# A gated delta rule kernel on one core: the chunk inverse by 64-token halves instead of 128-token chunks

## The chip, the core and the metric

The kernel runs on one core of a Trainium2 chip. The metric is the device time of one launch in microseconds (us). The engines meant below are TensorE (PE, with its weight loads as PEld), VectorE (DVE), ScalarE (ACT), GpSimd (POOL) and SyncE (SP), which here only issues DMAs.

## The reference

A layer with gated linear attention, followed by layer norm, a linear layer and a second layer norm, on x of 2 batches x 1024 tokens x 256 channels, all float32. The part that the change touches is the delta rule, for 32 value heads of 128 channels (two of them share one of 16 key heads):

```
state = state * exp(g_t)
kv_mem = einsum(state, k_t);  delta = (v_t - kv_mem) * b_t
state = state + outer(k_t, delta);  out = einsum(state, q_t)
```

Ahead of it stand the projections of q, k, v and z, a causal convolution of four taps and silu; behind it an RMS norm, a gate by silu(z) and the output projection.

## The kernel before

The tokens are cut into 8 chunks of P = 128. An item is one key head in one chunk, with U = 4 units (2 batches x 2 value heads); there are 16 x 8 = 128 items. In a chunk the rule becomes a triangular system: with M the strictly triangular 128x128 matrix of decayed key products of a unit, the corrections of all 128 tokens are inverse(I + M) times a right hand side. The kernel builds the inverse in two levels. GpSimd solves the eight 16x16 diagonal blocks of each unit, 32 lanes at once (`tl`), and DMAs put the small inverses on the diagonal of `tu` (plane 0 and its transpose in plane 1). TensorE then needs the part of M outside these blocks, `moff`, which GpSimd masks out of `mp`; N = the product of `moff` and `tu` vanishes in its eighth power, and the inverse follows from a series: `n1` (the product), `n1t` (its transpose), `n2` (its square), then v1 = tu - N tu, v2 = v1 + N^2 v1, v2 = v1 + N^2 v2 and `ufin` = v1 + N^2 v2. Each of the products is a group of four 128x128x128 matmuls, one for each unit, through the helper `units`.

The work is a software pipeline written out by hand. One turn of the loop, `body(t, ...)`, handles item t + 3 (m1: projections, convolution, decay and `mp`), item t + 2 (mb: the 16x16 solve on GpSimd and its DMAs), item t + 1 (m2: n1, n1t, n2) and item t (m3: the rest of the series, `dl`, y, output and state). Each engine runs its part of the turn strictly in the order of the code, with semaphores between the engines; four turns make a lap of the ring buffers. The order on each engine is thus a list fixed by hand.

Names that the text below uses. On PE: `project` (k, q, v0, v1 and z), ks and qs (keys and queries times the state), ot, qkt, vt (transposes), y = `ufin` times `dl`, py and up (what y gives to the output and to the state), kk (key products), wo (output projection). On DVE: `conv` (12 steps of the convolution), `silu2`, `dl`, the output sum `os`, the state update, then tq, rec, bp, wk, kd and last `mp`; behind `mp` it scales `os` by `rstd` from GpSimd and adds the output projection to `acc`. On SP, the chain of DMAs behind `mp`: m_rows (to DRAM), from_lanes (the solved blocks of the item before), lanes (the diagonal blocks back in), eight `tu` (the solved blocks to their places), gr (log decays of a later item).

## Time and profile before

| what | value |
|---|---|
| median of 3 runs | 2673.05 us (2671.72 to 2673.64) |
| the profiled execution, its own time | 2669.36 us |
| its span, first to last instruction | 2667.3 us |
| busy share PE, PEld | 97%, 89% |
| busy share DVE, POOL, ACT | 89%, 71%, 56% |
| mean granted TensorE clock | 0.993 |

PE is the engine whose matmuls fill the span; PEld is its weight loads, which overlap the matmuls. A row of the timeline gives start, busy time and a count of records merged; the busy time of merged PE records runs past the start of the next group, since matmuls are pipelined, so the pitch of a group is taken from start to start. One float32 matmul with accumulation leaves two records, a float32 transpose one. One turn of the loop is the distance between two starts of the same group.

### The profile page before, as it was taken

The numbers are of one execution on the slowest core, as the hardware profiler recorded it, in microseconds if no ns is written. First come the engines' busy times: TensorE is split into PE (matmuls) and PEld (weight loads), VectorE is DVE, ScalarE is ACT, GpSimd is POOL, SyncE is SP. The second block draws the span as 40 slices with busy tenths as digits, with TensorE's granted clock in tenths as the row PEclk, the third lists the DMA queues.
The fourth block names the chain that finished last, engine by engine and source line by source line (L and its number), as shares of the span: only waits on it lengthen the run. The fifth ranks groups of instructions, "written<-read, shape, count | busy, mean of one in ns | idle before, by whom it ended". The sixth has DMA issues, their size and how long they took to land.

```text
span 2667.3 us, 64664 instructions
## 1 busy us (share of the span) xinstructions
PE 2597.2 (97%) x17218; PEld 2368.2 (89%) x17218; DVE 2373.3 (89%) x5722; ACT 1499.8 (56%) x5081; POOL 1901.7 (71%) x4695
## 2 busy tenths in 40 slices
PE   4899999999999999999999999999999999999996
PEld 3799999999999999999999999999999999999995
DVE  3799999899998998999999999899999998999988
ACT  2455555555556555555555555655555555555562
POOL 0777777777777777777777777777777777777774
PEclk9899999999999999999999999999999999999998
DMA  3111121111111111111212112111111111111111
GB/s 123 45 44 37 39 48 40 43 41 43 39 40 44 41 47 32 41 46 40 48 35 49 35 40 48 35 49 39 45 37 37 48 40 43 41 47 36 40 43 38
DMA packets 323417, 116.54 MB, mean 44 GB/s; under 512 B 223864, under 2 KB 301512, under 8 KB 323144
## 3 DMA queue, kind: packets, MB, share of 16 engines
q1 hardware_dynamic: 318792, 99.44, 16.0%
q10 hardware_dynamic: 4608, 16.91, 2.1%
q8 instruction: 6, 0.10, 0.0%
q14 instruction: 11, 0.09, 0.0%
HBM read 71.35 MB, written 44.90 MB: 44 GB/s over the span
## 4 chain that ended last, share of the span: by engine, by line
PE 96%; DVE 2%; DMA 1%; issue 1%; POOL 1%; ACT 0%; SPq 0%; POOLq 0%; DVEq 0%; ACTq 0%
PE bank L322 40%; PE bank L328 17%; PE bank L334 8%; PE bank L389 8%; PE bank L458 8%; PE bank L430 4%; PE bank L419 2%; PE bank L413 2%; PE bank L450 2%; PE bank L425 2%; PE bank L295 1%; DMA nw<-normw 0%; DVE acc L824 0%; DVE stats L809 0%; POOL prod L902 0%
## 5 line engine op out<-in xcount | busy, mean ns | idle before, releaser
L902 POOL TENSOR_TENSOR prod<-lanes,tl 32x14 f32<-32x14 f32 (+6 forms) x1820 | 554.2, 305 | 142.5
L906 POOL TENSOR_TENSOR tl<-tl,prod 32x14 f32<-32x14 f32 (+6 forms) x1820 | 470.6, 259 | 142.6
L328 PE MATMUL bank<-xw,wh 128*128 (+1 forms) x2096 | 509.2, 385 | 4.9 <-DVE mp L775 2.6
L322 PEld LDWEIGHTS bank<-v,n 128*128 128x128 f32 x3072 | 381.9, 191 | 76.1 <-DVE v L717 37.8
L328 PEld LDWEIGHTS bank<-xw,wh 128*128 128x128 f32 x2096 | 379.6, 191 | 56.9 <-DVE mp L775 3.4
L322 PE MATMUL bank<-v,n 128*128 128x128 f32 x3072 | 427.0, 282 | 0.0
L694 DVE SCALAR_TENSOR_TENSOR ckq<-bank,wh,ckq 128x256 f32<-128x256 f32 x786 | 364.7, 477 | 11.6 <-ACT ckq L526 2.0
L694 DVE SCALAR_TENSOR_TENSOR cv<-bank,wh,cv 128x256 f32<-128x256 f32 x786 | 341.9, 476 | 10.8 <-ACT cv L526 6.1
L892 POOL TENSOR_TENSOR tl<-lanes,cst 32x256 f32<-32x256 f32 x130 | 109.0, 838 | 234.9 <-DMA lanes<-m_rows 234.9
L334 PE MATMUL bank<-state,kq 128*128 128x256 f32 x1024 | 262.9, 379 | 0.0
L874 POOL TENSOR_TENSOR moff<-mp,cst 128x512 f32<-128x512 f32 x130 | 211.1, 1624 | 65.0 <-DVE mp L775 65.0
L869 POOL TENSOR_TENSOR gm<-gr,cst 128x512 f32<-128x512 f32 x131 | 166.7, 1273 | 116.3 <-ACT dec L593 62.1
L389 PE MATMUL bank<-xw,wh 128*128 (+1 forms) x1048 | 248.1, 378 | 0.7 <-DVE ckq L694 0.7
L458 PE MATMUL bank<-wo,og 128*128 128x256 f32 x1032 | 243.9, 379 | 0.9 <-DVE og L786 0.9
L526 ACT ACTIVATE ckq<-bank,wh 128x256 f32<-128x256 f32 x262 | 124.3, 474 | 213.1 <-PE bank L328 213.1
L775 DVE SCALAR_TENSOR_TENSOR mp<-bank,bp,dec 128x256 f32<-128x256 f32 x524 | 217.2, 477 | 14.8 <-ACT dec L593 2.3
L579 ACT ACTIVATE junk<-os 128x128 f32<-128x128 f32 x512 | 152.0, 298 | 133.1 <-DVE os L743 133.1
L552 ACT ACTIVATE os<-bank,si 128x128 f32<-128x128 f32 x512 | 146.4, 369 | 142.3 <-PE bank L334 142.3
L531 ACT ACTIVATE n<-bank 128x512 f32<-128x512 f32 x258 | 153.1, 593 | 123.4 <-PE bank L322 123.4
L458 PEld LDWEIGHTS bank<-wo,og 128*128 128x128 f32 x1032 | 196.0, 190 | 27.8 <-issue 1.1
L389 PEld LDWEIGHTS bank<-xw,wh 128*128 128x128 f32 x1048 | 187.6, 189 | 23.4 <-DVE ckq L694 1.5
L526 ACT ACTIVATE cv<-bank,wh 128x256 f32<-128x256 f32 x262 | 124.1, 475 | 148.5 <-PE bank L328 148.5
(127 smaller groups left out, 5738.1 us busy)
## 6 DMA issues: line engine op xcount, KB each, us to landing
gr<-g_rows SPq DMA_DIRECT2D x132, 256.0 KB, 3.2
m_rows<-mp SPq DMA_DIRECT2D x130, 256.0 KB, 2.3
tu<-from_lanes SPq DMA_DIRECT2D x1032, 8.0 KB, 1.8
wh<-wall ACTq DMA_DIRECT2D x16, 776.0 KB, 4.2
...
wo<-wout ACTq DMA_DIRECT2D x16, 256.0 KB, 2.8
...
```

The source lines that it names most:

```text
L322: last = nc.tensor.matmul(bank(g, U, P)[:, u], left(u), right(u), start=True, stop=True)
L328: last = nc.tensor.matmul(bank(g, NB, WIN), w[:, n, k, :], xw[:, cx, k, :, :], start=k == 0, stop=k == KT - 1)
L334: last = nc.tensor.matmul(bank(g, NB, 2 * P)[:, b], kq[:, r3, b, n, :], state[:, b].rearrange("p v d -> p (v d)"), start=True, stop=True)
L389: last = nc.tensor.matmul(zb[:, v], w[:, 4 + v, k, :], xw[:, cx, k, :, TAPS - 1:WIN], start=k == 0, stop=k == KT - 1)
L458: last = nc.tensor.matmul(bank(22, NB, HID)[:, b], og[:, NV * b + v], wo[:, v, :], start=v == 0, stop=v == NV - 1)
L526: nc.scalar.activation(dst, bank(g, NB, WIN)[:, :, 0:P], ACT.Copy, scale=taps[:, TAPS * n:TAPS * n + 1]).then_inc(a_tap, 1)
L694: nc.vector.scalar_tensor_tensor(dst, bank(g, NB, WIN)[:, :, i:i + P], taps[:, TAPS * n + i:TAPS * n + i + 1], dst, ALU.mult, ALU.add).the ...
L775: nc.vector.scalar_tensor_tensor(mp[:, r1, u], bank(20, 4, P)[:, 2 * (u // NV):2 * (u // NV) + 2], bp[:, u:u + 1], bc(dec[:, u], 1, 2), AL ...
L869: nc.gpsimd.tensor_tensor(gm[:], gr[:, (r + 1) % 2].rearrange("p (u i) -> p u i", u=U), bc(never, 1, U), ALU.add).then_inc(g_gm, 1)
L874: nc.gpsimd.tensor_tensor(moff[:, eb_], mp[:, rb, :, 0, :], bc(off, 1, U), ALU.mult).then_inc(g_off, 1)
L902: nc.gpsimd.tensor_tensor(part, bc(lanes[:, j, j + 1:], 2, j), bc(tl[:, 0, j, 0:j], 1, n), ALU.mult).then_inc(g_step, 1)
L906: nc.gpsimd.tensor_tensor(tl[:, 0, j + 1:, 0:j], tl[:, 0, j + 1:, 0:j], part, ALU.subtract).then_inc(g_step, 1)
```

## The change

Each unit's 128x128 triangle is now handled as two 64x64 triangles (tokens 0 to 63 and 64 to 127) and one 64x64 square that links them. HB is 64; `tu` keeps only 64 columns for each partition, with a third plane that holds two identities. The pair of triangles sits in the upper left and lower right quarter of TensorE's array: the new helper `tiles` issues, for each unit, one 64x64x64 matmul on partitions 0 to 63 and one on 64 to 127. Inside a half N vanishes in its fourth power, so the series is shorter: `nn` holds -N and its transpose (group n), one group gives N^2-type products (sq), one addition on DVE gives `vn`, and one group more (x) gives the two inverses, with a transposed copy of the first. The lower left quarter is then two products of 64x64, w = the square of `mp` times the first inverse, and xo = that times the second, stored by ScalarE into `uf`, which takes the place of `ufin`. In `uf` the upper triangle's quarter stays zero from a memset at the start.

`moff` and its mask are gone: the 16x16 diagonal blocks of `mp` are set to zero in place by eight DMAs for each item, behind m_rows, from a block of zeros in the constants. On ScalarE the three copies of n1, n1t and n2 (512 columns each) give way to nn (512 columns), one of 512 columns on 64 partitions (both outer planes of `uf`), and three of 256 columns on 64 partitions. On DVE four additions of 512 columns become one. Further, qkt moves ahead of up and kk ahead of vt on PE, the squares of qkt ahead of those of `os` on ScalarE, tq ahead of the state update on DVE, and nkr and nk to the head of the turn on GpSimd.

```
-        moff = sb("moff", [P, 2, U, P])
-        tu = sb("tu", [P, 2, 2, U, P])
-        ufin = sb("ufin", [P, U, P])
+        tu = sb("tu", [P, 2, 3, U, HB])
+        uf = sb("uf", [P, U, 3 * HB])
...
-        n1, n1t, n2 = (sb(n, [P, U, P]) for n in ("n1", "n1t", "n2"))
-        v1, v2 = sb("v1", [P, U, P]), sb("v2", [P, U, P])
+        nn = sb("nn", [P, 2, U, HB])
+        vn = sb("vn", [P, 2, U, HB])
+        wx = sb("wx", [P, U, HB])
...
                     for p in range(NBLK):
-                        sp.dma_start(tu[BLK * p:BLK * (p + 1), rt, :, :, BLK * p:BLK * (p + 1)],
+                        at = BLK * p % HB
+                        sp.dma_start(tu[BLK * p:BLK * (p + 1), rt, 0:2, :, at:at + BLK],
                                      from_lanes[p].rearrange("h u a b -> a (h u) b")).then_inc(blocks_out, 16)
+                if steady or mb >= 0:
+
+                    wait(sp, zeroed, zeroed_m)
+                    for p in range(NBLK):
+                        own = slice(BLK * p, BLK * (p + 1))
+                        sp.dma_start(mp[own, rb, :, 0, own],
+                                     cst[own, C_ZERO:C_ZERO + U * BLK].rearrange("a (u b) -> a u b", u=U)).then_inc(zeroed, 16)
...
-                if do3:
-                    pe.wait_ge(a_nt, m3 + 1)
-                    units(0, p_v1m, lambda u: n1[:, u], lambda u: tu[:, r3 % 2, 1, u])
+                halves = (slice(0, HB), slice(HB, P))
+
+                def tiles(g, done, *products):
+
+                    for u in range(U):
+                        for n, left, right in products:
+                            for h in halves:
+                                last = nc.tensor.matmul(ps[g % 8][h, HB * (U * n + u):HB * (U * n + u + 1)],
+                                                        left(u, h), right(u, h), start=True, stop=True)
+                    last.then_inc(done, 1)
...
 
+                    pe.wait_ge(in_x, 16)
+                    pe.wait_ge(d_vn, m3 + 1)
                     pe.wait_ge(d_kd, m1)
-                    pe.wait_ge(a_n2, m3 + 1)
-                    pe.wait_ge(d_v1, m3 + 1)
-                    units(1, p_v2m, lambda u: n2[:, u], lambda u: v1[:, u])
+                    top = halves[0]
+                    for u in range(U):
+                        for h in halves:
+                            nc.tensor.matmul(ps[1][h, HB * u:HB * (u + 1)], vn[h, 1, u], vn[h, 0, u], start=True, stop=True)
+                        last = nc.tensor.matmul(ps[1][top, HB * (U + u):HB * (U + u + 1)], vn[top, 0, u], vn[top, 1, u],
+                                                start=True, stop=True)
+                    last.then_inc(p_x, 1)
+
+                    times_state(7, 1, p_qs)
 
                     to_channels(m3)
 
-                    times_state(7, 1, p_qs)
-
-                    pe.wait_ge(d_v2, m3 + 1)
-                    pe.wait_ge(a_vt, U * m1)
-                    units(3, p_v3m, lambda u: n2[:, u], lambda u: v2[:, u])
-
-                wait(pe, d_v2, m3 + 1)
+                    pe.wait_ge(in_x, 16)
+                    pe.wait_ge(a_xt, m3 + 1)
+                    pe.wait_ge(d_acc, m3 + 1)
+                    for u in range(U):
+                        last = nc.tensor.matmul(ps[6][HB:P, HB * u:HB * (u + 1)], mp[0:HB, r3, u, 0, HB:P], uf[0:HB, u, P:P + HB],
+                                                start=True, stop=True)
+                    last.then_inc(p_w, 1)
+
+                if do3:
+                    pe.wait_ge(a_xt, m3 + 1)
+                    pe.wait_ge(a_xl, m3 + 1)
                 project(9, 2, p_v0)
                 pe.wait_ge(d_cvk, m1 + 1)
                 project(10, 3, p_v1)
                 if do3:
 
-                    pe.wait_ge(d_acc, m3 + 1)
-                    pe.wait_ge(d_v3, m3 + 1)
-                    units(6, p_v4m, lambda u: n2[:, u], lambda u: v2[:, u])
+                    pe.wait_ge(in_x, 16)
+                    pe.wait_ge(a_w, m3 + 1)
+                    pe.wait_ge(a_xl, m3 + 1)
+                    for u in range(U):
+                        last = nc.tensor.matmul(ps[6][0:HB, HB * (U + u):HB * (U + u + 1)], wx[HB:P, u], uf[HB:P, u, HB:P],
+                                                start=True, stop=True)
+                    last.then_inc(p_xo, 1)
 
...
-                    units(11, p_y, lambda u: ufin[:, u], lambda u: dl[:, u])
+                    pe.wait_ge(a_xo, m3 + 1)
+                    pe.wait_ge(a_vt, U * m1)
+                    pe.wait_ge(blocks_out, 16 * NBLK * (m2 + 1))
+                    pe.wait_ge(zeroed, 16 * NBLK * (m2 + 1))
+                    units(11, p_y, lambda u: uf[:, u, 0:P], lambda u: dl[:, u])
 
                 if do2:
-                    pe.wait_ge(blocks_out, 16 * NBLK * (m2 + 1))
-                    pe.wait_ge(g_off, m2 + 1)
-                    units(13, p_n, lambda u: moff[:, e2, u], lambda u: tu[:, e2, 0, u])
+                    pe.wait_ge(in_x, 16)
+                    if not steady:
+                        pe.wait_ge(blocks_out, 16 * NBLK * (m2 + 1))
+                        pe.wait_ge(zeroed, 16 * NBLK * (m2 + 1))
+                    tiles(13, p_n, (0, lambda u, h: mp[h, r2, u, 0, h], lambda u, h: tu[h, e2, 0, u]),
+                          (1, lambda u, h: tu[h, e2, 0, u], lambda u, h: mp[h, r2, u, 0, h]))
...
+                    wait(pe, d_og, m3 + 1)
                     pe.wait_ge(a_n, m2 + 1)
-                    pe.wait_ge(a_nt, m2 + 1)
-                    units(21, p_n2, lambda u: n1t[:, u], lambda u: n1[:, u])
+                    tiles(16, p_sq, (0, lambda u, h: nn[h, 0, u], lambda u, h: tu[h, e2, 1, u]),
+                          (1, lambda u, h: nn[h, 1, u], lambda u, h: nn[h, 0, u]))
...
                 if do3:
+                    copy(uf[top, :, HB:P], by_unit(part(6, top, 1, 2)), p_xo, a_xo, m3)
                     act.wait_ge(d_og, m3 + 1)
                 act.wait_ge(p_z, m1 + 1)
...
                         act.dma_start(wh[:], wall[loop[0] + 1]).then_inc(in_w, 16)
...
+                    dve.wait_ge(p_sq, m3 + 1)
+                    nc.vector.tensor_tensor(vn[:].rearrange("p n u c -> p (n u c)"),
+                                            tu[:, r3 % 2, 1:3].rearrange("p n u c -> p (n u c)"), bank(16), ALU.add).then_inc(d_vn, 1)
+                conv((0, 1))
                 nc.vector.tensor_tensor(si[:, r1], sc[:, m1], sc[:, m1], ALU.max).then_inc(d_si, 1)
-                if do3:
-                    dve.wait_ge(p_v1m, m3 + 1)
-                    nc.vector.tensor_tensor(v1[:], tu[:, r3 % 2, 1], bank(0, U, P), ALU.subtract).then_inc(d_v1, 1)
-                conv((0, 1), (0, 2), (0, 3), (1, 1))
-                if do3:
-                    dve.wait_ge(p_v2m, m3 + 1)
-                    dve.wait_ge(d_v1, m3 + 1)
-                    nc.vector.tensor_tensor(v2[:], v1[:], bank(1, U, P), ALU.add).then_inc(d_v2, 1)
...
-                    wait(pool, p_nt, mb - 1)
-                    nc.gpsimd.tensor_tensor(moff[:, eb_], mp[:, rb, :, 0, :], bc(off, 1, U), ALU.mult).then_inc(g_off, 1)
```

PE, second turn of a lap, before: the groups from the second state product to y; `v,n` are N^2 times v1 or v2, `cst,os` is ot, 262 columns are `project`.

```order
L322 MATMUL bank<-v,n 128x128 [waits dve_v1,act_n2,dve_kd]
L322 MATMUL bank<-v,n 128x128 x3
L450 MATMUL bank<-cst,os 128x128 [waits dve_on]
L450 MATMUL bank<-cst,os 128x128 x3
L334 MATMUL bank<-state,kq 128x256 x2
L322 MATMUL bank<-v,n 128x128 [waits act_vt,dve_v2]
L322 MATMUL bank<-v,n 128x128 x3
L328 MATMUL bank<-xw,wh 128x262 [waits dve_v2]
L328 MATMUL bank<-xw,wh 128x262
...
L328 MATMUL bank<-xw,wh 128x262 [waits dve_cvk]
...
L322 MATMUL bank<-v,n 128x128 [waits dve_v3,dve_acc]
```

The same stretch now: `vn` is the group x (twelve small matmuls), `uf,mp` is w, `uf,wx` is xo.

```order
L385 MATMUL bank<-vn 64x64 [waits dve_kd,dve_vn,in_x]
L385 MATMUL bank<-vn 64x64
L386 MATMUL bank<-vn 64x64
...
L344 MATMUL bank<-state,kq 128x256 x2
L487 MATMUL bank<-cst,os 128x128 [waits dve_on]
...
L398 MATMUL bank<-uf,mp 64x64 [waits dve_acc,act_xt,in_x]
L398 MATMUL bank<-uf,mp 64x64 x3
L338 MATMUL bank<-xw,wh 128x262 [waits act_xl,act_xt]
...
L338 MATMUL bank<-xw,wh 128x262 [waits dve_cvk]
...
L414 MATMUL bank<-uf,wx 64x64 [waits act_xl,act_w,in_x]
L414 MATMUL bank<-uf,wx 64x64 x3
```

The three groups of four large matmuls in this stretch have become three groups of small ones (twelve, four and four), ot stands behind qs instead of ahead of it; v0 waits for both copies out of bank 1 (act_xl, act_xt), and w for the first of them.

PE, the same turn, from y on, before; `tu,moff` is N, `cst,n` its transpose.

```order
L322 MATMUL bank<-dl,ufin 128x128 [waits dve_u,dve_dl]
L322 MATMUL bank<-dl,ufin 128x128 x3
...
L322 MATMUL bank<-tu,moff 128x128 [waits pool_off,blocks_out]
L322 MATMUL bank<-tu,moff 128x128 x3
L322 MATMUL bank<-ys,mp 128x128 [waits act_y]
L322 MATMUL bank<-ys,mp 128x128 x3
L322 MATMUL bank<-ys,kd 128x128 [waits act_o1]
```

And now, where `tu,mp` and `mp,tu` are the sixteen matmuls of group n.

```order
L430 REGISTER_ALU [waits act_vt,act_xo,dve_dl]
L332 MATMUL bank<-dl,uf 128x128 [waits zeroed,blocks_out]
L332 MATMUL bank<-dl,uf 128x128 x3
L356 MATMUL bank<-tu,mp 64x64 [waits in_x]
...
L356 MATMUL bank<-mp,tu 64x64 x2
...
L332 MATMUL bank<-ys,mp 128x128 [waits act_y]
L332 MATMUL bank<-ys,mp 128x128 x3
L449 MATMUL bank<-cst,kq 128x128 [waits dve_kq,dve_cv0]
```

The wait for the blocks' DMAs has moved from group n to y, ahead of it, and y waits as well for the DMAs of zeros and for ScalarE's last copy into `uf`.

DVE, from the output sum to the head of the next turn, before.

```order
L701 SCALAR_TENSOR_TENSOR vch<-vch,cv 128x512 [waits act_thv,pe_vt]
L743 TENSOR_TENSOR os<-os,bank 128x512 [waits act_o1,pe_py]
L747 SCALAR_TENSOR_TENSOR state<-state,si,bank 128x128 [waits pe_up]
L747 SCALAR_TENSOR_TENSOR state<-state,si,bank 128x128 x3
L750 SCALAR_TENSOR_TENSOR eq<-tq,si 128x4
L754 SCALAR_TENSOR_TENSOR var<-sso,eq 128x4 [waits act_sso,dve_eq]
...
L757 SCALAR_TENSOR_TENSOR tq<-ss,eps 128x4 [waits act_ss]
...
L768 TENSOR_TENSOR kd<-bank,wk 128x512 [waits pe_qkt,dve_wk]
L775 SCALAR_TENSOR_TENSOR mp<-bank,bp,dec 128x256 [waits act_dec,pe_kk]
...
L780 TENSOR_TENSOR os<-os,rstd 128x512 [waits pool_rstd]
```

And now.

```order
L740 SCALAR_TENSOR_TENSOR cv<-bank,wh,cv 128x2x128 [waits dve_tap_v1]
L779 TENSOR_TENSOR os<-os,bank 128x512 [waits act_o1,pe_py]
L780 SCALAR_TENSOR_TENSOR eq<-tq,si 128x4
L747 SCALAR_TENSOR_TENSOR vch<-vch,cv 128x512 [waits act_thv,pe_vt]
...
L786 SCALAR_TENSOR_TENSOR tq<-ss,eps 128x4 [waits act_ss]
L791 SCALAR_TENSOR_TENSOR state<-state,si,bank 128x128 [waits pe_up]
...
L805 SCALAR_TENSOR_TENSOR var<-sso,eq 128x4 [waits act_sso,dve_eq]
L808 TENSOR_TENSOR kd<-bank,wk 128x512 [waits pe_qkt,dve_wk]
L815 SCALAR_TENSOR_TENSOR mp<-bank,bp,dec 128x256 [waits act_dec,pe_kk]
...
L820 TENSOR_TENSOR os<-os,rstd 128x512 [waits pool_rstd]
...
L757 TENSOR_TENSOR vn<-tu,bank 128x512 [waits pe_sq]
```

tq no longer waits behind the state update, the output sum waits for py ahead of silu of v, and the first instruction of the next turn is the addition that gives `vn`.

## Rows read from the trace of the kernel before

**Rows 1.** The page, busy time of each engine.
```profile
PE 2597.2 (97%) x17218; PEld 2368.2 (89%) x17218; DVE 2373.3 (89%) x5722; ACT 1499.8 (56%) x5081; POOL 1901.7 (71%) x4695
```

**Rows 2.** Two turns by windows; columns as the heading row says.
```profile
core 0: us, PE busy (x) PEld busy (x) DVE busy (x) ACT busy (x) POOL busy (x), PEclk, DMA share, GB/s
1300.06:1319.78 19.72, 19.72 (x134) 18.02 (x132) 17.87 (x44) 11.48 (x40) 14.51 (x36) 1.00 0.15 35
sum 39.41, PE 39.41 PEld 36.03 DVE 35.73 ACT 22.88 POOL 29.04; mean PE 19.70 PEld 18.01 DVE 17.86 ACT 11.44 POOL 14.52
```

**Rows 3.** Timeline of PE in one turn: start, busy, group, records.
```profile
1304.53 1.13 PE L322 MATMUL bank<-v,n 128*128 128x128 f32 x8
1305.50 0.60 PE L450 MATMUL bank<-cst,os 128*128 128x128 f32 x4
...
1306.86 1.16 PE L322 MATMUL bank<-v,n 128*128 128x128 f32 x8
1307.85 1.94 PE L328 MATMUL bank<-xw,wh 128*128 x8
1309.63 1.05 PE L322 MATMUL bank<-v,n 128*128 128x128 f32 x8
1310.52 1.89 PE L389 MATMUL bank<-xw,wh 128*128 x8
1312.25 1.05 PE L322 MATMUL bank<-dl,ufin 128*128 128x128 f32 x8
1313.14 1.06 PE L322 MATMUL bank<-tu,moff 128*128 128x128 f32 x8
1314.03 1.12 PE L322 MATMUL bank<-ys,mp 128*128 128x128 f32 x8
...
1315.88 0.60 PE L413 MATMUL bank<-cst,n 128*128 128x128 f32 x4
1316.31 0.60 PE L419 MATMUL bank<-cst,kq 128*128 128x128 f32 x4
```

**Rows 4.** The preamble on PE: line 295 alone, then the timeline.
```profile
L295 PEld LDWEIGHTS bank<-wabs,xw x64: 289/333/338, 14.9 to 28.3; 128*128 128x128 f32 x64
L295 PE MATMUL bank<-wabs,xw x64: 421/421/447, 14.9 to 28.4; 128*128 128x64 f32 x64
```
```profile
43.99 2.08 PE L302 MATMUL bank<-mp,cst 128*128 128x512 f32 x2 [15.20 <-DVE mp L660]
45.86 1.91 PE L304 MATMUL bank<-cst,mp 128*128 128x128 f32 x8
47.56 1.08 PE L306 MATMUL bank<-mp,cst 128*128 128x512 f32 x2
48.48 1.02 PE L307 MATMUL bank<-mp,cst 128*128 128x512 f32 x2
```

**Rows 5.** Timeline of DVE in the same turn.
```profile
1301.93 0.68 DVE L780 TENSOR_TENSOR os<-os,rstd 128x512 f32<-128x512 f32 x1
1302.53 0.68 DVE L792 TENSOR_TENSOR acc<-acc,bank 128x512 f32 x1
...
1316.08 1.13 DVE L747 SCALAR_TENSOR_TENSOR state<-state,si,bank 128x128 f32<-128x128 f32 x4
...
1318.32 0.26 DVE L757 SCALAR_TENSOR_TENSOR tq<-ss,eps 128x4 f32<-128x4 f32 x1 [0.79 <-ACT junk L585]
...
1321.62 0.68 DVE L780 TENSOR_TENSOR os<-os,rstd 128x512 f32<-128x512 f32 x1
```

**Rows 6.** Timeline of SP's DMA issues, and the page's time to landing.
```profile
1302.04 0.39 SPq L248 DMA_DIRECT2D m_rows<-mp  x1
...
1305.32 3.63 SPq L267 DMA_DIRECT2D tu<-from_lanes  x8
1309.44 0.36 SPq L222 DMA_DIRECT2D gr<-g_rows  x1
1321.73 0.39 SPq L248 DMA_DIRECT2D m_rows<-mp  x1
```
```profile
gr<-g_rows SPq DMA_DIRECT2D x132, 256.0 KB, 3.2
tu<-from_lanes SPq DMA_DIRECT2D x1032, 8.0 KB, 1.8
```

**Rows 7.** Timeline of POOL: the head of a turn, the solve's ends.
```profile
1302.09 1.65 POOL L874 TENSOR_TENSOR moff<-mp,cst 128x512 f32<-128x512 f32 x1 [0.50 <-DVE mp L775]
...
1306.45 0.84 POOL L892 TENSOR_TENSOR tl<-lanes,cst 32x256 f32<-32x256 f32 x1 [1.76 <-DMA lanes<-m_rows]
...
1318.52 1.00 POOL L915 TENSOR_TENSOR rstd<-var,mhalf 128x4 f32<-128x4 f32 x1
```

More of the change, by code:

```diff
@@ L28 @@
 NBLK = P // BLK
+HB = P // 2
 LANES = NBLK * U
@@ L62, in build @@
         ident, le, gt = cst[:, C_ID:C_ID + P], cst[:, C_LE:C_LE + P], cst[:, C_GT:C_GT + P]
-        ones, off = cst[:, C_ONE:C_ONE + P], cst[:, C_OFF:C_OFF + P]
+        ones = cst[:, C_ONE:C_ONE + P]
         never = cst[:, C_NEG:C_NEG + P]
@@ L405, in body @@
                     units(14, p_py, lambda u: mp[:, r3, u, 1, :], lambda u: ys[:, u])
-                    pe.wait_ge(a_o1, 4 * (m3 + 1))
-                    units(15, p_up, lambda u: kd[:, r3, u], lambda u: ys[:, u])
-                if do2:
-                    wait(pe, d_og, m3 + 1)
-                    pe.wait_ge(a_n, m2 + 1)
-                    for u in range(U):
-                        last = nc.tensor.transpose(bank(16, U, P)[:, u], n1[:, u], ident)
-                    last.then_inc(p_nt, 1)
                 pe.wait_ge(d_cv0, m1 + 1)
@@ L420, in body @@
                 last.then_inc(p_qkt, 1)
+                if do3:
+                    pe.wait_ge(a_o1, 4 * (m3 + 1))
+                    units(15, p_up, lambda u: kd[:, r3, u], lambda u: ys[:, u])
+                pe.wait_ge(d_z, m1 + 1)
+                for b in range(NB):
+                    last = nc.tensor.matmul(bank(20, NB, 2 * P)[:, b], kq[:, r1, b, 0, :],
+                                            kq[:, r1, b].rearrange("p n i -> p (n i)"), start=True, stop=True)
+                last.then_inc(p_kk, 1)
                 pe.wait_ge(d_v, m1 + 1)
@@ L426, in body @@
                 last.then_inc(p_vt, 1)
-                pe.wait_ge(d_z, m1 + 1)
-                for b in range(NB):
-                    last = nc.tensor.matmul(bank(20, NB, 2 * P)[:, b], kq[:, r1, b, 0, :],
-                                            kq[:, r1, b].rearrange("p n i -> p (n i)"), start=True, stop=True)
-                last.then_inc(p_kk, 1)
                 if do3:
@@ L572, in body @@
                         act.dma_start(wh[:], wall[loop[0] + 1]).then_inc(in_w, 16)
-                if do2:
-                    copy(n1, 13, p_n, a_n, m2)
+                act.wait_ge(p_qkt, m1 + 1)
+                wait(act, d_tq, m1)
+                for n in range(2 * NB):
+                    nc.scalar.activation(junk[:, n], bank(17, 4, P)[:, n], ACT.Square,
+                                         accum_out=ss[:, n:n + 1]).then_inc(a_ss, 1)
                 if do3:
@@ L580, in body @@
                                              accum_out=sso[:, u:u + 1]).then_inc(a_sso, 1)
-                act.wait_ge(p_qkt, m1 + 1)
-                wait(act, d_tq, m1)
-                for n in range(2 * NB):
-                    nc.scalar.activation(junk[:, n], bank(17, 4, P)[:, n], ACT.Square,
-                                         accum_out=ss[:, n:n + 1]).then_inc(a_ss, 1)
-                if do2:
-                    copy(n1t, 16, p_nt, a_nt, m2)
                 act.wait_ge(g_gm, m1 + 1)
@@ L613, in _ @@
             nc.vector.memset(os_[:], 0.0).then_inc(d_on, 1)
-            nc.vector.memset(tu[:], 0.0)
+            nc.vector.memset(tu[:, :, 0:2], 0.0)
+            nc.vector.memset(uf[:], 0.0)
             nc.vector.memset(half[:], 0.5)
@@ L617, in _ @@
             nc.vector.memset(eps[:], L2_EPS)
+            dve.wait_ge(in_c, 16 * 5)
+            for e in range(2):
+                for h in (slice(0, HB), slice(HB, P)):
+                    nc.vector.tensor_copy(tu[h, e, 2], bc(ident[h, h], 1, U))
             nc.vector.memset(sc[:, ITEMS:], 0.0).then_inc(pre, 1)
-            dve.wait_ge(in_c, 16 * 5)
             dve.wait_ge(pre_p, 1)
@@ L863, in body @@
                 r1, rb, r3 = (r + AHEAD) % RING, (r + 2) % RING, r
-                eb_ = (r + 2) % 2
+                if steady or mb >= 0:
+                    pool.wait_ge(d_tq, mb + 1)
+                    nc.gpsimd.tensor_tensor(nkr[:], tq[:, rb, 0:NB], half[:, 0:NB], ALU.pow).then_inc(g_nkr, 1)
+                    pool.wait_ge(g_nkr, mb + 1)
+                    wait(pool, a_vt, U * mb)
+                    nc.gpsimd.tensor_tensor(by_batch(nk[:]), bc(nkr[:], 2, NV), by_batch(si[:, rb, 5, :]), ALU.mult).then_inc(g_nk, 1)
                 pool.wait_ge(rows_in, 16 * (m1 + 1))
```

97 lines of the change are left out of this document (49 added, 48 removed).

## The prediction

> **What bounds the kernel now.** I read the page's busy times first: PE 97%, DVE and PEld 89% each [rows 1]. The windows over one turn say the same more sharply: the turn lasts 19.72 us and PE is busy for 19.72 us of it at a granted clock of 1.00 (the level of 2.4 GHz), DVE for 17.87, POOL for 14.51, ACT for 11.48 [rows 2]. In PE's timeline each group starts where the one before it leaves off [rows 3]. So PE's own list of matmuls sets the turn, and whatever shortens that list shortens the turn until DVE or a chain of waits takes over. The sum is made against the profiled execution, 2669.36 us by its own time. With 128 turns of 19.70 us (mean of two windows, [rows 2]) the loop is 2521.6 us; the rest, preamble, first turns and final layers, is 147.8 us, and I leave it as it is, since the few memsets and copies added there replace a larger memset. The timed median stands 3.7 us above the profiled execution.
>
> **What leaves PE.** Pitches from start to start [rows 3]: N with the masked matrix 0.89 us (1313.14 to 1314.03, eight records, so 111 ns each), N^2 times v1 0.97 us, N^2 times v2 0.99 and 0.89 us, the transpose of n1 0.43 us. The groups N tu and N squared have the same form as the first of these, so 0.89 us each. Together 4 x 0.89 + 0.97 + 0.99 + 0.43 = 5.95 us. What stays on PE is 19.70 - 5.95 = 13.75 us; reordering qkt, up, kk and vt changes no cost by itself.
>
> **What comes to PE.** 52 small matmuls a turn (n 16, sq 16, x 12, w 4, xo 4), each two records as all float32 products here: 104 records against the 52 that go. So everything hangs on what one 64x64x64 record costs, which no row shows. The nearest rows are in the preamble [rows 4]: 64 records with 64 moving columns and 128 columns of weights in 14.9 to 28.4 us, 13.5 / 63 = 214 ns each. Eight records with 128 moving columns take 1.70 us behind them, 213 ns each. Both run at about half pace: the pair of 512 columns from 43.99 takes 1.87 us against 0.92 us for such a pair from 47.56 on. So halving the moving columns alone gained nothing: the loading of 128 columns of weights is then as long as the streaming of 128 columns. At full pace both are the 111 ns of rows 3. Here both sizes are halved, which gives 55 ns a record if both scale. Upper bound: neither helps, 111 ns. Lower bound: the two quarters of a pair also work side by side, 28 ns for the records that have a partner. With partners for n, sq and two of three in x, the time is that of 64 streamed records: n and sq 16 each, x 16 (its top quarter has two products to the other's one), w and xo 8 each: 64 x 0.055 = 3.5 us. Without partners 104 x 0.055 = 5.7 us. At the upper bound 11.5 us.
>
> A second unknown is the change between full and quarter matmuls, ten times a turn (five small groups). A group's busy time runs 1.06 - 0.89 = 0.17 us past the next start [rows 3]; if the array must empty at each change, that overlap is lost, 10 x 0.17 = 1.7 us, and with one weight load of 0.11 us no longer hidden, 10 x 0.28 = 2.8 us. If nothing is emptied it is 0. The row that it is nearest to would be none, so I take half of the overlap, 0.085 x 10 = 0.85 us, because weight loads of the next group need not wait for results, and keep 0 and 2.8 for the range.
>
> By the Trainium skill (TensorEngine Tiling, Key Properties) tiles can load weights and multiply in parallel, but changing the tiling mode drains TensorE. Taken at its word the second half makes this 17.25 + 1.7 to 2.8, which is the rival on switches below; no row here shows either half.
>
> PE's turn is then 13.75 + 3.5 + 0.85 = 18.1 us.
>
> **The other engines, and what is next.** DVE loses three net additions of 512 columns at a pitch of 0.60 us (1301.93 to 1302.53, [rows 5]): 17.87 - 1.8 = 16.1 us of work, below PE's. POOL loses the mask, 1.65 us [rows 7]; it is not awaited in steady state, so this is worth nothing directly. ACT trades three copies of 512 columns for two such and three of 256; at 11.48 us it has room.
>
> Two chains come near, though. **The DMA chain.** `mp` ends at 1301.93 + 0.08; call it X = 1302.0. The eight tu DMAs are issued from 1305.32 to 1308.95, the last lands about 1.8 us after its issue at 1308.5, so at X + 8.3 [rows 6]. Before, group n waits for that at X + 11.1 [rows 3], cover 2.8 us. Now y waits for it, ahead of n. Behind y stand y 0.89, n 0.9 (paired), py 0.93 us (half of py and up, 1314.03 to 1315.88); then DVE adds the output sum (0.60), eq, silu of v (0.26 + 0.60), tq to the end of `mp` (1318.32 to 1321.62, so 3.3, [rows 5]), state 1.1 and var 0.2: X to X is 8.3 + 2.7 + 6.1 + 0.3 for handing over (my guess for four hand-overs), 17.4 us. This is a floor: 2375 us. It bites for a turn below 17.4 only, so at 18.1 it costs nothing, but every drain inside n lengthens it too. **The rstd chain.** POOL's solve starts at X + 4.45 and rstd ends at 1319.52, X + 17.5 [rows 7]; `mp`'s successor on DVE (os times rstd, behind which `acc`, `vn` and thus group x queue) waits for it. In a turn of 19.7 us it has 2.1 us of cover, at 18.1 still 0.5, at 17.5 none. The eight zero DMAs at 3.63 / 8 = 0.45 us of issue take 3.6 us of SP, behind tu, so X + 6.95 to X + 10.6; gr behind them then lands at X + 10.6 + 3.2 = X + 13.8, ahead of its use at X + 17.5; SP was idle from 1309.8 to 1321.7 [rows 6]. They hide as long as the turn is above some 15 us. The ScalarE copies that w, v0 and xo wait for lie behind at least 1.36 us of qs and ot (for w and v0) or 1.78 us of v0 and v1 (for xo) [rows 3], against 0.5 to 1.0 us of copying: hidden.
>
> **The sum.** 128 x 18.1 + 147.8 = 2464.6 us against 2669.4: a gain of 205 us, 7.7%. Added to the medians' level this is some 2465 to 2470.
>
> **The rivals.** (1) The forecast: quarters side by side, changes of mode cheap (0.15 to 1.35 us a turn): turns of 17.4 to 18.6, 2375 to 2530 us, chance 0.45. For it: nothing in the list of a pair depends on the other quarter, and the unit order leaves a partner next to every product of n and sq. (2) Half of the gain: either no overlap of the quarters but free changes (13.75 + 5.7 = 19.45 us, 2637 us), or overlap with the pipeline emptied (17.25 + 1.7 = 18.95 us, 2573 us): 2530 to 2660 us, chance 0.27. (3) No change: 0.04. (4) Slower, by the emptying of the array at ten changes a turn, with records of 55 ns one after the other: 13.75 + 5.7 + 1.7 = 21.15 us, 2855 us; with overlap and the full 2.8 us it is 20.05 us, 2714 us. It decides from 0.25 us of switching a turn without overlap and from 2.45 us with it. Against it: group changes between full matmuls cost nothing visible today [rows 3]. Chance 0.21. (5) A fixed cost per record near 111 ns: 13.75 + 11.5 = 25.25 us, 3380 us. Chance 0.03; the preamble's 214 ns is explained by its 128 columns of weights.
>
> **How the numbers follow.** A measurement of this kernel can tell about 0.2% from no change. Faster 0.45 + 0.27 = 0.72, same 0.04, slower 0.24. The likeliest is (1), at its middle value 2465. Its own range is 2375 to 2530. The range for 8 in 10 runs from the floor of the DMA chain, 2375, to the overlap case with all of the switching, 2710; left out are most of (4), (5) and a turn below 17.4.
>
> **What the changed profile would show.** If right: a turn of 17.4 to 18.6 us; small groups n and sq of 32 records each at a pitch of 0.9 to 1.1 us, x near 1.0, w and xo near 0.5; PE busy nearly throughout; DVE busy over 88% of the turn. Pitch of n near 1.8 us says the quarters take turns. A gap of 0.1 to 0.3 us ahead of and behind each small group says the array empties. PE idle ahead of y with tu's DMA as releaser would show the DMA chain, PE idle ahead of x with DVE's `vn` as releaser the rstd chain. The prediction fails if a record costs more than 55 ns without a partner, or if the chain through ScalarE's copies, which I count as hidden, ends later than its cover.

## The result, and the profile after

The changed kernel takes 2629.04 us (median of 4 runs, 2628.45 to 2629.96) against 2672.39 us (2669.84 to 2673.64): a ratio of 0.9839, interval 0.9822 to 0.9856. It is 43 us faster where 205 were forecast. The profiled execution took 2629.19 us with a span of 2627.1; its row of busy times answers to [rows 1]:

```profile
PE 2535.3 (97%) x23918; PEld 2125.7 (81%) x23918; DVE 2197.2 (84%) x5343; ACT 1550.4 (59%) x5335; POOL 1692.0 (64%) x4565
```

PE is still at 97%, with 6,700 more records. One turn by windows, for [rows 2]:

```profile
core 0: us, PE busy (x) PEld busy (x) DVE busy (x) ACT busy (x) POOL busy (x), PEclk, DMA share, GB/s
1300.01:1319.33 19.32, 19.21 (x185) 16.11 (x185) 16.41 (x41) 11.85 (x41) 12.95 (x36) 1.00 0.18 37
```

The turn went from 19.70 to 19.35 us (19.32 and 19.37 in two windows). Single turns vary a little; the mean of 118 turns, from the sixth start of `si` on DVE to the 124th, went from 19.69 to 19.38 us. 128 x 0.31 = 40 us is the whole gain between the two profiled executions (2669.36 and 2629.19 us), so the fixed rest, 149 us in both, did not move. PE is busy for 0.1 us less than the turn, which [rows 2] did not show. PE's timeline over this turn, for [rows 3]: start, busy, group, records.

```profile
1301.09 2.04 PE L338 MATMUL bank<-xw,wh 128*128 x8
1303.03 1.13 PE L344 MATMUL bank<-state,kq 128*128 128x256 f32 x4
1304.27 0.33 PE L385 MATMUL bank<-vn 64*64 64x64 f32 x4
...
1305.31 1.13 PE L344 MATMUL bank<-state,kq 128*128 128x256 f32 x4
1306.28 0.60 PE L487 MATMUL bank<-cst,os 128*128 128x128 f32 x4
1306.81 0.67 PE L398 MATMUL bank<-uf,mp 64*64 64x64 f32 x8
1307.41 2.04 PE L338 MATMUL bank<-xw,wh 128*128 x8
1309.38 0.68 PE L414 MATMUL bank<-uf,wx 64*64 64x64 f32 x8
1309.99 2.00 PE L422 MATMUL bank<-xw,wh 128*128 x8
1311.82 1.05 PE L332 MATMUL bank<-dl,uf 128*128 128x128 f32 x8
1312.80 0.33 PE L356 MATMUL bank<-tu,mp 64*64 64x64 f32 x4
1312.97 0.28 PE L356 MATMUL bank<-mp,tu 64*64 64x64 f32 x4
1313.08 0.28 PE L356 MATMUL bank<-tu,mp 64*64 64x64 f32 x4
...
1313.88 1.16 PE L332 MATMUL bank<-ys,mp 128*128 128x128 f32 x8
...
1315.31 1.06 PE L332 MATMUL bank<-ys,kd 128*128 128x128 f32 x8
1316.20 1.03 PE L458 MATMUL bank<-kq 128*128 128x256 f32 x4
```

Inside group n four records follow each other every 0.117 us (1312.97 to 1313.08 and so on), 29 ns a record: two quarters at work side by side (a run below tests this). The x group has no wait in it either, but it starts late: the four records of `state,kq` ahead of it take 1.24 us from 1303.03 to 1304.27, the four behind it 0.97 us from 1305.31 to 1306.28. The reader should then look for what x waits for, and on DVE finds this, for [rows 5]:

```profile
1301.34 1.63 DVE L820 TENSOR_TENSOR os<-os,rstd 128x512 f32<-128x512 f32 x1
1302.89 0.68 DVE L832 TENSOR_TENSOR acc<-acc,bank 128x512 f32 x1
1303.49 0.68 DVE L757 TENSOR_TENSOR vn<-tu,bank 128x512 f32<-128x512 f32 x1
...
1304.48 0.17 DVE L760 TENSOR_TENSOR si<-sc 128x28 f32 x1
...
1315.08 0.69 DVE L779 TENSOR_TENSOR os<-os,bank 128x512 f32<-128x512 f32 x1 [1.28 <-PE bank L332]
```

The output times rstd takes 1.63 us instead of the 0.68 us of [rows 5]. POOL at that time, for [rows 7]:

```profile
1299.22 1.02 POOL L954 TENSOR_TENSOR rstd<-var,mhalf 128x4 f32<-128x4 f32 x1 [0.77 <-DVE var L805]
1300.21 0.69 POOL L909 TENSOR_TENSOR nkr<-tq,half 128x2 f32<-128x2 f32 x1
1300.98 0.20 POOL L912 TENSOR_TENSOR nk<-nkr,si 128x4 f32<-128x4 f32 x1
1301.15 1.27 POOL L916 TENSOR_TENSOR gm<-gr,cst 128x512 f32<-128x512 f32 x1
```

rstd ends 1.1 us before DVE wants it; `gm` starts 0.2 us ahead of the slow DVE instruction, ends at 1302.42, and DVE's ends 0.55 us later, as though it had hardly begun until then. Both read and write SBUF only. In the kernel before, the same `gm` ran 1.6 us ahead of the output times rstd and ended before it began (1301.93, [rows 5]):

```profile
1300.32 1.27 POOL L869 TENSOR_TENSOR gm<-gr,cst 128x512 f32<-128x512 f32 x1 [0.51 <-ACT dec L593]
```

SP, for [rows 6]:

```profile
1304.78 3.63 SPq L269 DMA_DIRECT2D tu<-from_lanes  x8
1308.46 5.13 SPq L276 DMA_DIRECT2D mp<-cst  x8
```

### The profile page after: what moved, and what is told of

Read it like the earlier page. It is cut to its first block, busy times and chain, and to the rows that moved or that the text cites. A ratio compares the mean times of both kernels' runs of the same rounds, so it can differ in the third digit from the quotient of the medians.

```text
span 2627.1 us, 78626 instructions
## 1 busy us (share of the span) xinstructions
PE 2535.3 (97%) x23918; PEld 2125.7 (81%) x23918; DVE 2197.2 (84%) x5343; ACT 1550.4 (59%) x5335; POOL 1692.0 (64%) x4565
## 4 chain that ended last, share of the span: by engine, by line
PE 89%; DMA 4%; DVE 3%; issue 2%; ACT 1%; POOL 0%; SPq 0%; ACTq 0%; POOLq 0%; DVEq 0%
PE bank L338 19%; PE bank L332 12%; PE bank L344 10%; PE bank L422 10%; PE bank L356 10%; PE bank L495 7%; PE bank L385 4%; DMA wh<-wall 4%; PE bank L458 3%; PE bank L398 3%; PE bank L414 3%; PE bank L487 2%; PE bank L449 2%; PE bank L466 2%; PE bank L386 1%
## 5 line engine op out<-in xcount | busy, mean ns | idle before, releaser
L945 POOL TENSOR_TENSOR tl<-tl,prod 32x14 f32<-32x14 f32 (+6 forms) x1820 | 533.0, 293 | 142.5
L941 POOL TENSOR_TENSOR prod<-lanes,tl 32x14 f32<-32x14 f32 (+6 forms) x1820 | 487.9, 268 | 142.6
L338 PE MATMUL bank<-xw,wh 128*128 (+1 forms) x2096 | 534.4, 397 | 20.1 <-issue 8.0
L422 PE MATMUL bank<-xw,wh 128*128 (+1 forms) x1048 | 260.9, 390 | 0.0
L568 ACT ACTIVATE uf<-bank 64x256 f32<-64x256 f32 (+1 forms) x384 | 170.4, 444 | 94.3 <-PE bank L386 91.1
L779 DVE TENSOR_TENSOR os<-os,bank 128x512 f32<-128x512 f32 x128 | 88.0, 687 | 164.6 <-PE bank L332 164.6
L344 PEld LDWEIGHTS bank<-state,kq 128*128 128x128 f32 x1024 | 175.8, 189 | 59.0 <-DVE os L820 34.9
L820 DVE TENSOR_TENSOR os<-os,rstd 128x512 f32<-128x512 f32 x128 | 213.1, 1665 | 0.0
L608 ACT ACTIVATE zs<-bank 128x512 f32<-128x512 f32 x131 | 78.2, 597 | 172.2 <-PE bank L422 172.2
L954 POOL TENSOR_TENSOR rstd<-var,mhalf 128x4 f32<-128x4 f32 x128 | 130.2, 1017 | 76.1 <-DVE var L805 76.1
L625 ACT ACTIVATE junk<-bank 128x128 f32<-128x128 f32 x524 | 137.5, 277 | 51.1 <-PE bank L449 51.1
```

The lines of the kernel that those rows point to most:

```text
L338: last = nc.tensor.matmul(bank(g, NB, WIN), w[:, n, k, :], xw[:, cx, k, :, :], start=k == 0, stop=k == KT - 1)
L344: last = nc.tensor.matmul(bank(g, NB, 2 * P)[:, b], kq[:, r3, b, n, :], state[:, b].rearrange("p v d -> p (v d)"), start=True, stop=True)
L422: last = nc.tensor.matmul(zb[:, v], w[:, 4 + v, k, :], xw[:, cx, k, :, TAPS - 1:WIN], start=k == 0, stop=k == KT - 1)
L568: nc.scalar.activation(dst, src, ACT.Copy, scale=scale).then_inc(done, 1)
L820: nc.vector.tensor_tensor(os_[:], os_[:], bc(rstd[:], 2, P), ALU.mult).then_inc(d_on, 1)
L941: nc.gpsimd.tensor_tensor(part, bc(lanes[:, j, j + 1:], 2, j), bc(tl[:, 0, j, 0:j], 1, n), ALU.mult).then_inc(g_step, 1)
```

## The experiments

Two theories were put to the chip. A: each change between full and quarter matmuls costs about 0.15 us, and the meeting of `gm` with the output times rstd delays `vn` and so x. B: the growth at the group boundaries comes from something else that the change brought, above all from waits on PE's instructions. The last runs ask how far a better order goes. All ratios are against the kernel before, run beside them.

**gm behind the output.** POOL's gm waits for DVE's output times rstd.

```diff
                 wait(pool, a_dec, 4 * m1)
+                if steady:
+                    pool.wait_ge(d_on, m3 + 1)
                 nc.gpsimd.tensor_tensor(gm[:], gr[:, (r + 1) % 2]...
```

> The changed kernel, with one wait more: GpSimd's gm (the decay rows plus the mask, 1.27 us) starts only when DVE's os times rstd of the turn before is done, so the two no longer overlap. Theory A (the two engines exclude each other on this pair of instructions, and the late os delays acc, vn and group x): os times rstd falls from 1.65 us back to 0.68, the 0.33 us that PE waits ahead of group x goes, the turn falls from 19.35 to about 19.0 us and the time from 2629 to about 2587 us, ratio to the kernel before about 0.968. Rival (PE is the bound in any case, the wait ahead of x only moves): 2629 within 5 us. The small instruction si (0.17 us) may pay instead if it now meets gm.

2588.24 us (2587.22 to 2588.40), ratio 0.9678 (0.9662 to 0.9694): 41 us below the changed kernel. Its DVE and POOL timelines:

```profile
1300.51 0.68 DVE L820 TENSOR_TENSOR os<-os,rstd 128x512 f32<-128x512 f32 x1
1301.10 0.68 DVE L832 TENSOR_TENSOR acc<-acc,bank 128x512 f32 x1
```
```profile
1301.33 1.28 POOL L918 TENSOR_TENSOR gm<-gr,cst 128x512 f32<-128x512 f32 x1 [0.90 <-DVE os L820]
```

The same instruction takes 0.68 us again, and its window shows PE without a gap:

```profile
1299.00:1318.00 19.00, 19.00 (x185) 16.19 (x184) 15.67 (x42) 11.87 (x41) 12.87 (x36) 1.00 0.20 38
```

gm now runs beside `acc`, which reads a bank of PSUM, and neither is longer. So the lost 0.33 us a turn is this meeting. Only 0.33 of 0.97 us shows, because a loop closes through DVE: x, 10.6 us of PE's list up to the end of py, the output sum that waits for it, then DVE up to `vn` and x again. In the changed kernel it measures 10.6 + 0.2 + 5.6 (output sum to the end of mp) + 1.55 (start of the slow instruction to that of `acc`) + 0.6 + 0.78 (start of `vn` to x) = 19.33 us, the turn. With 0.6 in place of 1.55 it is 18.4, below PE's own 19.0. (The mean turn, taken as above, is 19.06 us here.)

**sq in two pieces**, around half of the output projection: two more changes of mode, the same matmuls (on top of e1).

```diff
-                    out_project(m3)
+                    out_project(m3, (0,))
...
+                    squares((0, 1))
+                if do3:
+                    out_project(m3, (1,))
+                if do2:
+                    squares((2, 3))
```

> The kernel with gm behind os, and group sq split: units 0 and 1, then the second half of the output projection, then units 2 and 3. Twelve changes a turn in place of ten, the same matmuls, no wait added. Theory A (the array empties at each change): 0.3 us a turn more than the kernel with gm behind os, so 38 us more. Rival B (waits cost, changes are free): the same time as that kernel within 5 us.

2635.27 us, ratio 0.9854 (0.9837 to 0.9870): 47 us over e1, 0.37 us a turn, 0.18 us for each added change. PE's timeline:

```profile
1301.15 1.03 PE L503 MATMUL bank<-wo,og 128*128 128x256 f32 x4
1302.11 0.33 PE L356 MATMUL bank<-tu,nn 64*64 64x64 f32 x4
...
1302.72 1.13 PE L503 MATMUL bank<-wo,og 128*128 128x256 f32 x4
1303.79 0.33 PE L356 MATMUL bank<-tu,nn 64*64 64x64 f32 x4
```

Half a projection lasts 0.96 us ahead of a small group (1301.15 to 1302.11) and 1.07 us between two (1302.72 to 1303.79), where half of an unbordered group of this form, such as the one of line 389 in [rows 3], takes 1.73 / 2 = 0.87. The cost sits at both borders, and nothing waits there.

**Five waits more**, on values reached long before, ahead of full groups (on top of e1).

```diff
+                pe.wait_ge(in_x, 16)
                 pe.wait_ge(d_cvq, m1 + 1)
```

> The kernel with gm behind os, and five waits more on PE, on a count that was reached at the start of the program, ahead of the groups z, py, up, kk and wo. Theory A (a change between full and quarter matmuls costs by itself): 2588 us within 5, as without them. Rival B (each wait ahead of a group costs, and the quarter groups lose by their extra wait of this kind): at 0.15 us each, 0.75 us a turn, 96 us more.

2587.63 us, ratio 0.9695 (0.9679 to 0.9712), beside 2588.24. A wait that is already met cost nothing ahead of full groups. Ahead of small groups it was not tried by itself, but the run before this one lost 47 us with no wait added. So the changed kernel's additional waits are not the loss, and B falls.

**The quarters apart**: in n and sq all products of the upper quarter, then all of the lower (on top of e1).

```diff
-                    for u in range(U):
-                        for n, left, right in products:
-                            for h in halves:
+                    for h in halves:
+                        for u in range(U):
+                            for n, left, right in products:
```

> The kernel with gm behind os, and in groups n and sq all matmuls of the upper quarter first, then all of the lower one; same matmuls, same changes, but neighbours now use the same quarter. If quarters work side by side only when they alternate (as the trace of the changed kernel, 117 ns for four records, suggests): 55 to 58 ns a record, n and sq 1.8 to 1.9 us each instead of 0.93, the turn 1.7 us longer, about 215 us more than the kernel with gm behind os. Rival: the 29 ns a record are the cost of a small matmul in any order: no difference.

2792.58 us, ratio 1.0444 (1.0426 to 1.0461): 204 us over e1, 1.6 us a turn. The group of line 356 in e1, then here:

```profile
L356 PE MATMUL bank<-tu,mp 64*64 64x64 f32 x2064 | 133.8, 225 | 6.0 <-issue 6.0
```
```profile
L356 PE MATMUL bank<-tu,mp 64*64 64x64 f32 x2064 | 230.7, 225 | 5.5 <-issue 5.5
```

The mean of one record is the same; only the overlap is gone. The gain by pairing is real, and it hangs on quarters taking turns in the program's order.

**n directly behind xo** (on the changed kernel): one small block instead of two, so two changes fewer.

```diff
+                    tiles(13, p_n, ...)        # behind tiles of xo
                 pe.wait_ge(d_cvq, m1 + 1)
...
-                    tiles(13, p_n, ...)        # behind y
```

> The changed kernel with group n (sixteen quarter matmuls) moved to directly behind group xo, ahead of z: eight changes between full and quarter matmuls a turn in place of ten, same matmuls. Theory A (each change costs about 0.15 us, whatever is waited for): the turn falls by 0.3 us, 2629 to about 2590 us, ratio about 0.970. Rival B (the loss comes from the semaphore waits ahead of the groups and from group n's own work): nothing changes, 2629 within 5 us. Rival C: n now comes so early that it waits for the DMAs of tu; then PE shows a wait for them, and the time is 2600 to 2640 us.

2760.53 us, ratio 1.0323 (1.0305 to 1.0340): slower than either kernel, against every forecast. PE's timeline shows a new wait:

```profile
1301.38 1.16 PE L332 MATMUL bank<-ys,mp 128*128 128x128 f32 x8 [0.69 <-ACT ys L572]
```

Group n had been the cover for ScalarE's copy of y. Two changes saved are worth 0.3 us; the turn grew by 1.0. This wait alone, 0.69 us, does not explain that. Over the whole loop PE also waits 32.1 us for DVE's output times rstd and 15.6 us for the DMAs of tu, and on DVE a second instruction now meets POOL: tq, with 4 elements in a partition, takes 0.61 us in the mean (0.18 in the changed kernel), beside the end of POOL's solve:

```profile
1304.19 0.78 DVE L790 SCALAR_TENSOR_TENSOR tq<-ss,eps 128x4 f32<-128x4 f32 x1 [0.25 <-ACT junk L629]
```
```profile
1304.09 0.85 POOL L953 TENSOR_TENSOR tl<-tl,cst 32x256 f32<-32x256 f32 x1
```

How the growth divides among these was not tested.

**xo, n, y, z, py** (on top of e1): z covers the copy.

> The kernel with gm behind os; group n directly behind xo, then y, then z, then py, and ScalarE copies y ahead of its tanh of z. Eight changes a turn, and z (1.83 us) now stands between y and py as cover for ScalarE's copy, the cover that was lost when n alone was moved. By PE's list alone 0.3 us less than 19.0, 18.7 us, 2550 us. But n now waits for the DMAs of tu, at 8.3 us behind the end of mp, and n 0.95, y 0.98, z 1.83, py 1.0, 0.2 for handing over and 6.0 from the output sum to the next end of mp follow: 19.3 us a turn. So the DMA chain should set the turn: 2600 to 2630 us, with PE idle ahead of n on the DMAs of tu.

2761.36 us, ratio 1.0349 (1.0332 to 1.0366); missed again. From its waits (us in all, times, longest):

```profile
DVE zs L751 <- ACT zs L614: 386.0, 131, 9.0
...
PE bank L356 <- DMA tu<-from_lanes: 73.5, 125, 1.0
```

Two chains have come into the open: DVE's queue stands 2.9 us a turn before silu of z, with the output sum behind it, and n waits for its blocks' DMAs, 0.6 us a turn. (tq meets POOL here too, 0.54 us in the mean.) **With SP's order changed as well** (the reads from lanes ahead of the wait for mp, four of eight tu ahead of lanes, none waiting for acc):

> The same, and SP issues the two from_lanes ahead of its wait for mp, four of the eight tu between m_rows and lanes, and no longer waits for acc. The blocks should land some 2.5 us sooner, at about 5.7 us behind the end of mp. If the DMA chain set the turn of the kernel with n, y, z, it is open now and PE's list counts: 18.7 us a turn, about 2550 us, 38 us less than the kernel with gm behind os. If the change costs of the array were no more than waits, 2588 us.

2641.27 us, ratio 0.9893 (0.9877 to 0.9910): 120 us less, but missed as well. n waits for tu once only (1.8 us in all); DVE's wait for z remains with 275.3 us. **That SP order by itself** on e1:

> The kernel with gm behind os and only SP's new order. There y waits for the blocks with room to spare, so nothing changes: 2588 us within 5; lanes lands 0.9 us or less later and the solve with it, which rstd should bear.

2601.88 us, ratio 0.9751 (0.9735 to 0.9767), 14 us slower than e1 where no change was forecast: the lanes come later (POOL waits 486.9 us for them in all, 321.3 in e1), POOL's solve ends later, and DVE now waits for rstd, where e1 has 0.2 us of that wait in all:

```profile
DVE os L823 <- POOL rstd L959: 44.6, 88, 2.4
```

**Silu of z behind the output sum on DVE, tanh of v ahead of tanh of z on ScalarE**, and only the reads from lanes early on SP (on e6's order); then **vt ahead of kk**; then **vn ahead of acc** on DVE.

```diff
-                silu2(zs[:, r1], bank(12, U, P), a_thz, d_z)
...
                 if do3:
...
-                wait(dve, p_vt, m1)
-                silu2(flat(vch[:]), flat(cv[:]), a_thv, d_v)
+                silu2(zs[:, r1], bank(12, U, P), a_thz, d_z)
```

> The kernel with gm behind os and the order n, y, z, py on PE, as in the two runs before; further, ScalarE takes tanh of v ahead of tanh of z, DVE takes silu of v ahead of the output sum and silu of z behind it (it waited 2.1 to 2.9 us a turn for tanh of z there, ahead of the output sum), and SP issues only the two from_lanes ahead of its wait for mp, all eight tu behind lanes as in the changed kernel. What stood between py and the end of mp on DVE is then as long as in the kernel with gm behind os. If each change between full and quarter matmuls costs 0.15 to 0.18 us and no other chain has become longer, the turn is 18.65 to 18.7 us: 2540 to 2555 us, ratio 0.952. If the blocks land too late for n: up to 0.5 us a turn of PE waiting on the DMAs of tu, 2590 to 2620 us. If changes are free after all: 2588 us.

> The kernel before this one (order n, y, z, py; silu of z late on DVE) with vt ahead of kk on PE. In that kernel xo and n lie side by side and the groups around them are shorter by about 0.3 us together, but PE then waits 0.3 us a turn ahead of kk for silu of z, so the turn stayed at 18.95 us. With vt (0.43 us) as cover the wait should go: 18.65 us a turn, about 2550 us, ratio 0.956. If the saved changes were no real gain, the wait moves elsewhere and the time stays at 2588 us.

> The kernel with vt ahead of kk, and DVE's vn (the addition ahead of group x) moved ahead of acc, at the end of the turn. In that kernel single turns reach 18.65 us, as eight changes at 0.15 us allow, but others take 19.1 and 19.3, with PE waiting 0.2 to 0.4 us ahead of n for the blocks: mp ends too late against PE, and the loop from x over py, DVE's tail and vn back to x takes about 19.0. With acc out of that loop it is 0.6 us shorter, 18.4 us, so PE's list counts, 18.65 to 18.75 us a turn: 2548 to 2562 us. If the loop was not what held it: 2584 us again.

2588.52, 2584.02 and 2583.06 us; ratios 0.9712 (0.9696 to 0.9728), 0.9682 (0.9669 to 0.9695) and 0.9677 (0.9663 to 0.9690). The 173 us that this order of PE had cost over e1 are back, but eight changes a turn give little more than ten did in e1 (0, 4 and 5 us): all three forecasts, some 2550, are missed, and the first two times lie near the 2588 named for changes that cost nothing. Taken alone, these three runs speak against theory A. In the last of them n starts 0.71 us behind xo in the turn shown and 0.64 us in the mean of 115 turns; in the last run of this section, where nothing holds n up, it is 0.29 in every turn. So PE stands 0.35 us a turn ahead of n:

```profile
1308.68 0.68 PE L417 MATMUL bank<-uf,wx 64*64 64x64 f32 x8
1309.39 0.33 PE L356 MATMUL bank<-tu,mp 64*64 64x64 f32 x4
```

Its SP has issued the last of the eight tu at 1304.28 + 3.75 = 1308.03, with mp done at X = 1301.45, where the output times rstd starts:

```profile
1304.28 3.75 SPq L269 DMA_DIRECT2D tu<-from_lanes  x8
```

```profile
1301.45 0.68 DVE L821 TENSOR_TENSOR os<-os,rstd 128x512 f32<-128x512 f32 x1
...
1320.43 0.68 DVE L821 TENSOR_TENSOR os<-os,rstd 128x512 f32<-128x512 f32 x1
```

From X, by the starts in this turn: 7.94 to n, n 1.08, y 0.99, z 1.73, py 0.89, 0.20 to DVE's output sum, 6.15 to the end of mp. That is 18.98 us, the whole turn (1301.45 to 1320.43), and longer than the 18.65 of PE's list with eight changes. **vn ahead of acc on e1 alone:**

> The kernel with gm behind os (2588 us, ten changes a turn) and vn ahead of acc, nothing else. There PE's list is 13.75 + 3.7 + 10 x 0.15 = 18.95 us, as long as its turn of 19.0 us, so a shorter loop on DVE should bring nothing: 2588 us, at most 6 us less. A fall of more than 10 us would say that the price of a change was overrated and that the loop held that kernel too.

2588.36 us, ratio 0.9696 (0.9683 to 0.9709), the same as e1: there the DVE loop has cover, as worked out above, and PE's list is all.

**Two tu DMAs ahead of lanes, none waiting for acc** (on e11).

```diff
+                if back:
+                    sp.wait_ge(blocks_via, via_m)
+                    for p in range(2):
+                        sp.dma_start(tu[...], from_lanes[p]...).then_inc(blocks_out, 16)
...
-                    wait(sp, d_acc, read_m)
-                    for p in range(NBLK):
+                    for p in range(2, NBLK):
```

> The kernel with vn ahead of acc (2583 us), and SP issues two of the eight tu ahead of lanes and no longer waits for acc. That kernel's turn of 19.0 us is explained, if the DMA chain holds it: blocks landing 8.2 us behind the end of mp, then n 0.95, y 0.99, z 1.73, py 0.9, 0.2 for handing over, 6.15 on DVE to the next end of mp, 19.1 us. With the blocks 0.9 us sooner this chain is 18.2; the loop from lanes over the solve, from_lanes and two tu back to lanes is about 18.4; so PE's list with its eight changes counts, 18.65 to 18.8 us a turn, 2548 to 2568 us. If the two changes saved are worth nothing, or something else holds the turn: 2583 us within 5.

**2539.47 us** (2537.75 to 2539.80), ratio **0.9500** (0.9487 to 0.9513), faster than both kernels. SP now begins tu right behind m_rows and has issued the last at 1302.71, X + 5.6:

```profile
1297.14 0.40 SPq L257 DMA_DIRECT2D m_rows<-mp  x1
1297.68 0.91 SPq L263 DMA_DIRECT2D tu<-from_lanes  x2
...
1299.84 2.87 SPq L272 DMA_DIRECT2D tu<-from_lanes  x6
```

PE runs from xo into n with records of both side by side, no wait between:

```profile
1304.88 0.50 PE L420 MATMUL bank<-uf,wx 64*64 64x64 f32 x5
1305.17 0.27 PE L359 MATMUL bank<-tu,mp 64*64 64x64 f32 x2
...
1306.34 1.13 PE L335 MATMUL bank<-dl,uf 128*128 128x128 f32 x8
```

(2539.5 - 149) / 128 = 18.68 us a turn; the sum with eight changes is 13.75 + 3.7 + 8 x 0.15 = 18.65. The mean of 118 turns is 18.63 us here, 19.06 in e1 and 19.44 in the run with sq in two pieces: above 17.45 that is 0.148, 0.161 and 0.165 us for each of eight, ten and twelve changes. So eight changes agree with the price found from ten and twelve. The count is not quite clean: records of xo, which have no partner elsewhere, here run beside the first of n, and no run tells that gain from the two changes saved.

## Why the prediction was wrong

**What stays on PE, 13.75 us: right.** A full group with no border keeps its pitch: up takes 0.89 us (1315.31 to 1316.20), as groups of eight such records do in [rows 3]. Only those beside a small group are longer. The fixed rest held as well.

**The small products, 3.5 us: right, 3.7 measured.** 29 ns with a partner; without one the 64 records of n and sq take 1.6 us more (e4), 54 ns each: the lowest of the three prices that the prediction gave for a record was the true one. n and sq stream 0.93 us each, x 0.94, w and xo some 0.45 each. All five groups with what falls on their own side of the borders take 4.41 us, against 4.35 for products and changes together in the forecast, which looks like a hit and is not: the other half of each change is paid by the full groups beside them (k and q 1.94 us for 1.78 [rows 3], z 1.83 for 1.73, y 0.98 for 0.89).

**A change of mode, 0.085 us: the step that failed first.** It measures 0.15 to 0.18: (19.00 - 13.75 - 3.7) / 10 = 0.155 in e1, 0.18 for each of the two added in e3. That is the overlap of 0.17 us that a group has with the next one [rows 3], lost whole. The prediction had this number and took half of it on the argument that weight loads need not wait for results. It cost 10 x 0.07 = 0.7 us a turn, 90 us, and made rival (2)'s second case, 18.95 us a turn, the likely one. e1 is that case: 19.00 us. By the Trainium skill, TensorEngine Tiling (Array Packing), Key Properties, changing the tiling mode drains TensorE while tiles in one mode work in parallel; this case's traces agree with both, 0.15 to 0.18 us a change and 29 ns a paired record.

**POOL, "worth nothing directly": the step that failed second.** The term looked at who awaits POOL and not at whom POOL keeps off. It counted the mask alone and gave the new places of the other instructions no term. The mask stood behind gm, so its going does not move gm. By the rows, two other parts of the change do: nkr and nk (0.69 and 0.20 us) now run ahead of gm instead of behind the mask, and rstd ahead of them starts 2.1 us before the end of mp instead of 3.1, since it now waits for `var` on DVE. No run put them back one by one. So gm meets the output times rstd, 0.68 becomes 1.63 us, and x starts late by 0.33 us: 128 x 0.33 = 42 us, and e1 gave back 41. The trace of before had the same thing in it, in a row that nobody had to pay for: the 28 elements of `si` took

```profile
L709 DVE TENSOR_TENSOR si<-sc 128x28 f32 x128 | 84.3, 659 | 0.0
```

while the mask ran, and 172 ns now. 659 ns for 28 elements beside 680 for 512 should have been asked about. The Trainium skill, SBUF — State Buffer, "SBUF: two separate sides", says that a DVE operation with two SBUF inputs and a GpSimd operation that reads SBUF lock each other out for the whole instruction; the trace agrees (1.63 beside gm, 0.68 alone, and no loss for `acc`, which reads PSUM).

**DVE, ScalarE and the DMAs as hidden: right, with margins smaller than thought.** DVE's busy time is 16.4 us for the 16.1 forecast, of which the meeting is 0.97, while `si` gave back 0.49. The prediction named two chains near PE's list, but not the loop from x over py and DVE back to x; without the meeting that is still 18.4 us in the changed kernel, above the 18.1 forecast, though the changes inside it are part of the 18.4. No wait of PE in the changed kernel ends with a copy of ScalarE that matters to the turn. The eight zero DMAs take SP 5.13 us instead of 3.6, hidden. The rstd chain and the DMA chain were near as named: e8 opens the first by issuing the lanes later, e6 and e11 the second, where n has moved ahead of z.

**The sum.** 18.1 + 0.2 (products) + 0.7 (changes) + 0.33 (gm) = 19.33 us against 19.35 measured (19.38 in the mean). The result, 2629, lies in rival (2), 0.27; the forecast's own range ended at 2530.
